# Moving the blocks of the turned probabilities through DRAM, with one tile for each end

**Profiler page.** How to read it: one execution, slowest core, us unless ns; L and a number is a source line. 1 busy time by engine, 2 the same in 40 slices (tenths; PEclk the granted TensorE clock), 3 DMA queues, 4 the chain that set the end, 5 groups by cost and what they waited for, 6 DMA issues and landing times.

```text
span 1778.8 us, 55517 instructions
## 1 busy us (share of the span) xinstructions
PE 1764.6 (99%) x17508; PEld 1551.7 (87%) x17508; DVE 1453.8 (82%) x5774; ACT 1294.5 (73%) x5264; POOL 927.8 (52%) x1027
## 2 busy tenths in 40 slices
PE   9999999999999999999999999999999999999998
PEld 8888888888888888888888888888888888888886
DVE  6888888888888888888888888888888888888875
ACT  5877777777777777777777777777777777777775
POOL 5555555554555555555555555555455555555531
PEclk9999999999999999999999999999999999999998
DMA  6455555555555555555555555555555555555432
GB/s 199 133 151 149 156 150 145 156 149 141 155 155 141 150 154 147 150 141 159 150 142 153 156 141 150 147 154 150 141 159 151 141 150 155 146 150 140 140 99 82
DMA packets 198146, 261.48 MB, mean 147 GB/s; under 512 B 55376, under 2 KB 76112, under 8 KB 198096
## 3 DMA queue, kind: packets, MB, share of 16 engines
q1 hardware_dynamic: 198096, 260.86, 52.5%
HBM read 94.90 MB, written 33.68 MB: 72 GB/s over the span
## 4 chain that ended last, share of the span: by engine, by line
PE 96%; DVE 1%; DMA 1%; ACT 1%; POOL 1%; SPq 1%; issue 0%; DVEq 0%; POOLq 0%
PE bank_a L366 13%; PE bank_a L367 13%; PE bank_a L368 13%; PE bank_c L366 8%; PE quad L381 8%; PE bank_o L415 7%; PE bank_b L366 7%; PE bank_b L368 7%; PE bank_b L367 7%; PE bank_c L367 7%; PE bank_c L368 7%; SPq L290 1%; DMA spread<-row_stats 0%; ACT pr L579 0%; DMA row_stats<-moments 0%; POOL w_lo_v L1013 0%
## 5 line engine op out<-in xcount | busy, mean ns | idle before, releaser
L968 POOL TENSOR_TENSOR pr<-pr,inv_live 128x512 f32<-128x512 f32 x381 | 458.1, 1216 | 792.1 <-DVE inv_live L771 792.1
L579 ACT ACTIVATE pr<-a,negmax 128x128 f32<-128x128 f32 x2032 | 790.1, 393 | 0.5 <-DVE negmax L805 0.5
L805 DVE CUSTOM_DVE_ANT_0 a<-quad,adj 128x128 f32<-128x128 f32 x2032 | 444.3, 283 | 5.9 <-POOL adj L959 5.9
L784 DVE STREAM_TRANSPOSE blocks<-pr 128x1024 f32<-128x1024 f32 x252 | 313.9, 1246 | 144.2 <-POOL pr L968 113.5
L579 ACT ACTIVATION_READ_ACCUMULATOR pr<-a,negmax 128x1 f32 x2032 | 387.5, 191 | 0.0
L814 DVE TENSOR_REDUCE absmax<-a 128x8 f32<-128x1024 f32 x254 | 309.0, 1217 | 0.0
L606 ACT CAST o_hi<-bank_o 128x512 fp32r<-128x512 f32 x126 | 73.9, 586 | 298.4 <-PE bank_o L415 298.4
L366 PE MATMUL bank_c<-w_hi_v,h_hi 128*128 128x512 f32 x512 | 216.0, 422 | 0.0
L367 PE MATMUL bank_c<-w_lo_v,h_hi 128*128 128x512 f32 x512 | 202.7, 396 | 0.0
L368 PE MATMUL bank_c<-w_hi_v,h_lo 128*128 128x512 f32 x512 | 202.5, 395 | 0.0
L367 PE MATMUL bank_a<-w_lo_o,o_hi 128*128 128x512 f32 x500 | 197.7, 395 | 0.0
(11 more groups left out here) (118 smaller groups left out, 4367.7 us busy)
## 6 DMA issues: line engine op xcount, KB each, us to landing
prT<-blocks SPq DMA_DIRECT2D x2016, 64.0 KB, 2.0
xs<-in_x SPq DMA_DIRECT2D x64, 512.0 KB, 3.8
out<-xs SPq DMA_DIRECT2D x127, 256.0 KB, 2.2
xTs<-in_xT SPq DMA_DIRECT2D x62, 512.0 KB, 3.8
spread<-row_stats SPq DMA_DIRECT2D x62, 256.0 KB, 4.4
adjs<-in_adj SPq DMA_DIRECT2D x64, 128.0 KB, 3.5
pr<-in_L_gnn_Wq SPq DMA_DIRECT2D x4, 256.0 KB, 5.3
a<-in_L_gnn_Wk SPq DMA_DIRECT2D x4, 256.0 KB, 5.4
```

The source lines that it names most:

```text
L579: last = nc.scalar.activation(probs_of(b)[:, i, :], scores_of(b)[:, i, :], ACT.Exp, bias=negmax[:, b.parity, i:i + 1], scale=-1.0, accum_o ...
L784: nc.vector.transpose(blocks[b.parity][:, :, heads, :].rearrange("p j h q -> p h j q"), pr[:, heads, :].rearrange("p h (j m) -> p h j m", ...
L805: last = nc.vector.tensor_tensor_reduce(out=scores_of(b)[:, i, :], in0=quad[r][:, c, :], in1=adj2[:, b.parity, :], scale=-SCALE, scalar=3. ...
L968: nc.gpsimd.tensor_tensor(probs_of(b)[:, heads, :], probs_of(b)[:, heads, :], inv_live[:, b.parity, heads].unsqueeze(2).to_broadcast([P, K ...
```

**Starting point.**

| What | Value |
|---|---|
| time, median of 3 runs | 1773.01 us (1771.22 to 1779.67) |
| profiled execution, its own time | 1780.72 us |
| its span in the profile | 1778.8 us |
| TensorE matmul busy | 1764.6 us (99%) |
| VectorE, ScalarE, GpSimd busy | 82%, 73%, 52% |
| granted TensorE clock, mean | 0.995 |
| moved by DMA | 261.48 MB, mean 147 GB/s |

**Task.**

```python
h = jnp.maximum(_layernorm(x), 0.0)
q, k, v = (split_heads(h @ W.T) for W in (Wq, Wk, Wv))     # 16 heads
a = einsum('bhnd,bhmd->bhnm', q, k) * D**-0.5 + (adj + adj)[:, None]
a = where(any(a != 0, -1, keepdims=True), a, -inf)
p = softmax(a); p = where(isnan(p), 0, p)
o = einsum('bhnm,bhmd->bhnd', p, v)                        # heads joined again
out = x + o @ Wo.T
```

**Change tried.**

`blocks` and `prT` exist once instead of twice. A batch's turned blocks are stored to a DRAM tensor by halves of the heads, each half behind its turn, and are loaded from there in the next step by four DMAs, one for each group of 32 partitions. The load waits until the attention output of the batch before is done, and VectorE's first turn waits until both stores of the batch before have landed. The ring of 16 places of x becomes two tiles of four places, `xs` for the statistics and `rows` for the residual and the store, and x is loaded into both. Three spare tiles of the finish get a place of their own. The diff, cut to its core:

```diff
-    MOVES = [(i, j) for i in range(Q) for j in range(Q)]
-    MOVED = 16 * len(MOVES)
+    MOVED = 16 * Q
+    turned = nc.dram_tensor("turned", (BODY, P, Q, HEADS * BLK), F32).ap()
-        xs = sb("xs", [P, RING, BODY, D])
+        xs = sb("xs", [P, BODY, D])
+        rows = sb("rows", [P, BODY, D])
+        spares = sb("spares", [P, 3, HEADS, N])
-        blocks = [sb(f"blocks{i}", [P, Q, HEADS, BLK]) for i in range(2)]
-        prT = [sb(f"prT{i}", [P, Q, HEADS, BLK]) for i in range(2)]
+        blocks = sb("blocks", [P, Q, HEADS, BLK])
+        prT = sb("prT", [P, Q, HEADS, BLK])
 ...
-            def move_blocks(t):
-                sp.wait_ge(blocks_turned, t.count(2, 2))
-                for i, j in MOVES:
-                    sp.dma_start(prT[t.parity][BLK * j:BLK * j + BLK, i, :, :],
-                                 blocks[t.parity][BLK * i:BLK * i + BLK, j, :, :]
-                                 ).then_inc(blocks_moved[t.parity], 16)
+            def store_blocks(t, part):
+                heads = slice(part * HEADS * BLK // 2, (part + 1) * HEADS * BLK // 2)
+                sp.wait_ge(blocks_turned, t.count(2, part + 1))
+                sp.dma_start(turned[t.place][:, :, heads],
+                             blocks[:].rearrange("p j h q -> p j (h q)")[:, :, heads]).then_inc(blocks_out, 16)
+            def load_blocks(u):
+                if (u - 1).within(B):
+                    sp.wait_ge(oT_ready, u.count(1))
+                for j in range(Q):
+                    sp.dma_start(prT[BLK * j:BLK * j + BLK, :, :, :].rearrange("p i h q -> p i (h q)"),
+                                 turned[u.place, :, j, :].rearrange("(i p) x -> p i x", i=Q)
+                                 ).then_inc(blocks_moved, 16)
 ...
             def step(t, _):          # SyncE
+                if t.within(B):
+                    store_blocks(t, 0)
+                if (t - 1).within(B):
+                    load_blocks(t - 1)
                 if odd and (t + 3).within(B) and q.within(B):
                     store_row_stats(q)
-                if t.within(B):
-                    move_blocks(t)
-                if (t - 3).within(B):
-                    store(t - 3, halves)
 ...
                     load_adj(b)
+                if t.within(B):
+                    store_blocks(t, 1)
+                if (t - 3).within(B):
+                    store(t - 3)
                 if odd and (t + 3).within(B) and q.within(B):
                     load_spread(q)
+                if odd and t.within(B):
+                    if (t - 5).within(B):
+                        sp.wait_ge(out_done[(t - 5).place], (t - 5).of_group.count(4, 16))
+                        sp.wait_ge(out_done[(t - 4).place], (t - 4).of_group.count(4, 16))
+                    load_rows(t - 1)
             def finish(u2, u3, u4, t, u, v):
+                store_blocks(t, 0)
+                load_blocks(u4)
+                store_blocks(t, 1)
                 store(u2)
-                move_blocks(t)
-                for b in (u3, u4, t, u):
+                for b in (u4 - 4, t - 4):
+                    sp.wait_ge(out_done[b.place], b.of_group.count(4, 16))
+                load_rows(u4)
+                store(u3)
+                sp.wait_ge(blocks_out, t.count(32, 32))
+                load_blocks(t)
+                for b in (u2, u3):
+                    sp.wait_ge(out_done[b.place], b.of_group.count(4, 16))
+                load_rows(u)
+                for b in (u4, t, u):
                     store(b)
 ...
             def turn_blocks(b, part):          # VectorE
-                if part == 0 and (b - 2).within(B):
-                    dve.wait_ge(blocks_moved[b.parity], (b - 2 - b.parity).count(MOVED // 2, MOVED))
-                nc.vector.transpose(blocks[b.parity][:, :, heads, :].rearrange("p j h q -> p h j q"),
+                if part == 0 and (b - 1).within(B):
+                    dve.wait_ge(blocks_out, b.count(32))
+                nc.vector.transpose(blocks[:, :, heads, :].rearrange("p j h q -> p h j q"),
```

More of the change, by code:

```diff
@@ L138, in preln_graph_attention @@
         consts = sb("consts", [P, 3])
-        spare_a, spare_pr = (xs[:, i, :, :].rearrange("p s d -> p (s d)").rearrange("p (h n) -> p h n", h=HEADS)
-                             for i in range(2))
-        spare_prT = qk[:, 0, :, :, :].rearrange("p c i n -> p (c i n)").rearrange("p (i h q) -> p i h q", i=Q, h=HEADS)
+        spare_a, spare_pr = (spares[:, i, :, :] for i in range(2))
+        spare_prT = [qk[:, 0, :, :, :].rearrange("p c i n -> p (c i n)").rearrange("p (i h q) -> p i h q", i=Q, h=HEADS),
+                     spares[:, 2, :, :].rearrange("p h n -> p (h n)").rearrange("p (i h q) -> p i h q", i=Q, h=HEADS)]
         spare_o = [t[0][:, 0:KC // 2, :].rearrange("p c n -> p (c n)").rearrange("p (c n) -> p c n", c=KC)
@@ L153, in turned_of @@
         def turned_of(u):
-            return spare_prT if u.from_end(B) == 1 else prT[u.parity][:]
+            return spare_prT[u.from_end(B) - 1] if u.from_end(B) in (1, 2) else prT[:]
         def output_of(u):
             return spare_o if u.from_end(B) in (2, 4) else (o_hi[:], o_lo[:])
-        hn = [blocks[1][:, i, :, :].rearrange("p h q -> p (h q)") for i in range(BODY)]
+        hn = [prT[:, i, :, :].rearrange("p h q -> p (h q)") for i in range(BODY)]
         stage = [pr[:].rearrange("p h n -> p (h n)"), a[:].rearrange("p h n -> p (h n)"),
-                 blocks[0][:].rearrange("p j h n -> p (j h n)"), prT[0][:].rearrange("p i h n -> p (i h n)")]
+                 blocks[:].rearrange("p j h n -> p (j h n)"), spares[:, 0, :, :].rearrange("p h n -> p (h n)")]
         quad = [ctx.enter_context(nc.psum_tensor(f"quad{r}", [P, KC, N], F32)) for r in range(R)]
@@ L218, in preln_graph_attention @@
         y_done = sem("y_done")
-        blocks_moved = [sem(f"blocks_moved{i}") for i in range(2)]
+        blocks_out = sem("blocks_out")
+        blocks_moved = sem("blocks_moved")
+        rows_in = [sem(f"rows_in{i}") for i in range(2)]
         adj_doubled = sem("adj_doubled")
@@ L229, in preln_graph_attention, with steps @@
         block = ctx.enter_context(nc.Block())
-        def x_ring(b, halves):
-            return xs[:, halves[b.ahead % RING], b.place, :]
-        def steps(eng, step, finish, first=-LEAD, uses_x_ring=False):
+        def steps(eng, step, finish, first=-LEAD):
             for n in range(first, BODY * FIRST):
-                step(Batch(0, n), range(RING))
+                step(Batch(0, n), None)
             with eng.Fori(FIRST, LAST, 1) as g:
-                halves = [eng.snap((g + i) % RING) for i in range(RING)] if uses_x_ring else None
                 for s in range(BODY):
-                    step(Batch(g, s), halves)
+                    step(Batch(g, s), None)
             for n in range(BODY * LAST, B - FINISH):
-                step(Batch(0, n), range(RING))
+                step(Batch(0, n), None)
             finish(*(Batch(0, n) for n in range(B - FINISH - 3, B)))
@@ L249, in _, with load_x, load_rows @@
         def _(sp):
-            def load_x(b, halves=range(RING)):
-                sp.dma_start(xs[:, halves[b.ahead % RING], b.pair, :],
-                             x_of[b.group, :, b.pair, :]).then_inc(x_in[b.pair_parity], 16)
+            def load_x(b):
+                sp.dma_start(xs[:, b.pair, :], x_of[b.group, :, b.pair, :]).then_inc(x_in[b.pair_parity], 16)
+            def load_rows(b):
+                sp.dma_start(rows[:, b.pair, :], x_of[b.group, :, b.pair, :]).then_inc(rows_in[b.pair_parity], 16)
             def load_xT(b):
@@ L272, in load_spread, with store @@
                              ).then_inc(spread_in[b.pair_parity], 16)
-            def store(u, halves=range(RING)):
+            def store(u):
                 sp.wait_ge(y_done, u.count(1, 1))
-                sp.dma_start(out_of[u.group, u.place], x_ring(u, halves)).then_inc(out_done[u.place], 16)
+                sp.dma_start(out_of[u.group, u.place], rows[:, u.place, :]).then_inc(out_done[u.place], 16)
             def store_half(u, half):
@@ L283, in store_half @@
                 sp.dma_start(out_of[u.group, u.place][:, cols],
-                             x_ring(u, range(RING))[:, cols]).then_inc(out_done[u.place], 16)
-            def move_blocks(t):
-                sp.wait_ge(blocks_turned, t.count(2, 2))
-                for i, j in MOVES:
-                    sp.dma_start(prT[t.parity][BLK * j:BLK * j + BLK, i, :, :],
-                                 blocks[t.parity][BLK * i:BLK * i + BLK, j, :, :]
-                                 ).then_inc(blocks_moved[t.parity], 16)
+                             rows[:, u.place, cols]).then_inc(out_done[u.place], 16)
+            def store_blocks(t, part):
[10 more added lines that the diff above has]
+                                 ).then_inc(blocks_moved, 16)
             def load_weight(i, src, cols, signal):
@@ L309, in _, with step @@
             load_adj(Batch(0, 0))
```

(58 more changed lines are left out.)

**Forecast.** TensorE was taken to bound the kernel at 13.9 us a batch, with both new waits fitting. 1773 us plus 4 (finish net +3, first loads perhaps +1) gave 1777 us, range 1769 to 1800.

**Effect.** The edit cost 10.1% of the run time.

The changed kernel takes 1950.42 us (median of 4 runs, 1946.4 to 1956.82), against 1772.12 us for the kernel before beside it: 1.1011 times as long, 95% interval 1.0986 to 1.1037. It is 178 us slower, and far outside the range that was forecast.

The account below looks back on a forecast made before the run.

Parts of the forecast that it names:

- no change: Whole kernel: about the same time as before, chance 0.67, against 0.06 for faster and 0.27 for slower.
- 7 us of room: VectorE, one blocks tile: second turn ends at 911.65, next first turn is due at 918.8, leaving 7 us for the store.
- about 4 us for a 512 KB transfer behind up to 2 us of the load of the batch before: SyncE's queue: time for the second half's store to land, said to fit in the 7 us before VectorE's next first turn.
- VectorE's own pauses absorb a late store in odd steps.: VectorE, odd steps: a late store of the second half is absorbed by its pauses, so both new waits fit.
- The rival: Odd steps: 3.6 MB queue up, second half lands late, TensorE loses 1 us in 63 pairs: about 1840 us; slower overall 0.27.
- The 16 moves a batch: SyncE's queue: taking these moves off it gains little, as they cost TensorE nothing today.
- Volume alone is no limit: DMA queue: 427 MB at the old busy rate fill about 1530 us, 86% of the span.
- the 279 GB/s that were taken: DMA queue: rate while busy in the kernel before, used to price the 427 MB of the changed one.
- The single prT: Load into prT: starts after TensorE's products and is due a period later, 13.9 us against about 6, so it fits.
- The finish: End of run: a 3.3 us wait goes, loads of batches B-4 and B-3 add about 3 us each, net +3 us.
- The start: Start of run: the first loads add perhaps 1 us.

**Why the prediction was wrong.**

The forecast was 1777 us, "no change" the likeliest. The kernel took 1950.4 us, 10% more than before.

**The main cause.** With one tile for the turned blocks, VectorE can't turn a batch before both stores of the batch before have landed in DRAM, and the second one lands 7 to 9 us after its turn. That makes a loop of 13.9 and 16.0 us in turn, longer than the 13.63 us of TensorE. VectorE waited 425.6 us for these stores. With a second tile, and the same 427 MB through the same queue, the kernel took 1788.7 us, and the step was 13.63 us again: 162 of the 178 us were gone. The parts of the loop (5.2 us from the first turn to the second, 1.24 for the second, 0.1 to the issue, 7.4 or 9.3 to the landing) add up to 13.9 and 15.8 us. TensorE's granted clock, in the mean 0.977 instead of 0.995, is in none of these parts, and with the store only moved ahead of other DMAs it was 0.995 again while the kernel still took 1869.9 us.

**The step that failed.** The prediction saw this wait and gave it 7 us of room, against "about 4 us for a 512 KB transfer behind up to 2 us of the load of the batch before", so about 6 us. The room was about right: 13.63 less 5.2 between the two turns and 1.24 for the second is 7.2 us. The time of the store was not: it landed after 7.4 us in even and 9.3 us in odd steps (medians). The 4 us held for a nearly empty queue, where such a store landed in 3.3 to 3.7 us. The wait behind the loads was the larger miss: the store's first piece moved 4.1 us (even) and 4.7 us (odd) after its issue, against 1.2 us in an empty queue. The rest came from pieces that took turns with those of the loads, and in odd steps from a landing 1.5 us after the last piece instead of 0.5.

The Trainium skill says in "DMA: Bandwidth & Descriptors", section "Queues, rings and completion order", that each DMA engine takes the descriptors of a ring in their order. By that rule a store waits for the loads issued ahead of it, as all transfers of this kernel go through one queue. The traces agree in part, by the 4.1 and 4.7 us above: with the store ahead of row statistics, x, xT and adj the kernel took 1869.9 us, and with three of the four loads of the blocks left out 1807.6 us, but neither came back to 1772 us.

**"VectorE's own pauses absorb a late store in odd steps."** They did not. VectorE sat idle for 2.5 to 4.5 us ahead of each first turn in the steps looked at. The second turn comes 5.2 us behind that first turn, and its store behind it, so a late landing is handed on and not made up.

**The rival.** The way to slower that the prediction named, a second half that lands late in odd steps, is what happened; it was priced at 1 us a pair of steps and 1840 us. The pair grew from 27.25 to 29.87 us, 2.6 us, and even steps overran by 0.3 us of that. The range ended at 1800 us, below this rival, although by its own figures the room and the landing differed by a microsecond.

**What held.** The 16 moves a batch cost TensorE nothing that could be gained: with them gone and two tiles kept the step stayed at 13.63 us. Volume alone is no limit: 427 MB fit, as the kernel with two tiles shows at 239 GB/s; and leaving out the second load of x (1937.9 us) gained only 12 us. The queue was slower while busy than the 279 GB/s that were taken: 426.45 MB in 87.9% of 1945.2 us is 249 GB/s. The single prT was right as well: TensorE waited 9.0 us for it in the whole run, and one prT was kept where the step was 13.63 us.

**The finish** was forecast at +3 us net, the start at +1. From the last first turn to the end it is 48.0 us against 43.3 us before: the mechanism was right (TensorE waited 4.7 and 4.0 us for the last loads of prT, where 3 us each were forecast), the size 1.7 us short. The start added nothing: the first turn came at 39.1 us in both kernels.

**What stays open.** What a store waits for in this queue is more than the bytes ahead of it. Moving the 2 KB store of row statistics behind it brought the kernel with a quarter of the loads from 1807.6 to 1770.8 us, but the changed kernel from 1950.4 to 2101.6 us. In both, the odd steps' store then landed 3.2 us after its last piece instead of 0.5 to 1.5 us. With all loads in place the even steps' store was late as well (8.7 us), since two loads that wait for the statistics then stood close ahead of it. Why the statistics hold back the landing of a store ahead of them is not shown.

**What to carry to other kernels.**

Before a second home of a tile is given up, write down the whole loop that the next write then closes (produce, issue, land, produce again) and compare it with the step of the bounding engine; take the landing time at the load that the queue will have, not from a row of a half-empty one. A fuller queue with two homes (94% busy) cost nothing a step here, while one home took 9% longer than two. In a range, a loop whose slack is a microsecond deserves its price inside the range.

**What the runs showed of the hardware.**

- The same 512 KB store landed after 3.3 us in a nearly empty queue and after 9.2 us behind 1.7 MB of loads. With 0.9 MB of loads and the row statistics ahead of it, it took 8.7 us.
- It landed about 0.5 us after its last piece had moved, but 3.2 us after it where a 2 KB store in pieces of 8 bytes was issued right behind it.
- That store of 2 KB in 256 pieces of 8 bytes landed after 5.7 us in the kernel with a quarter of the loads, at 918.0 us. Its pieces had moved by 913.7 us, for the next 1.9 us nothing moved, and from then to the landing only 0.14 MB did. The page "DMA: Bandwidth & Descriptors" of the Trainium skill, section "Specifications", asks for pieces of at least 512 B for full rate. The trace agrees in that this landing took longer than that of 512 KB in pieces of 1 KB in a nearly empty queue (3.3 us).
- In the changed kernel the DMA engines were 90% busy or more while the loads of the blocks ran, at 139 to 252 GB/s (927.4 to 932.2 us), and as busy at up to 383 GB/s at the second half's store, as the two lines of the changed kernel from 921 to 937 us show (40 slices of 0.4 us):

```profile
DMA  0000079999954489999999999999999999998969
GB/s 0 0 0 0 0 269 384 389 277 187 108 51 56 154 297 312 251 215 220 230 190 222 252 200 185 139 173 175 326 376 379 383 330 238 300 243 179 154 87 164
```

The first peak is the first half's store, the plateau the loads of the blocks with the row statistics and xT behind them, the second peak adj and the second half's store. Which transfer a slice belongs to is read from the sizes of the pieces and the order of issue.
